# Three instead of two groups of nodes with an early and a late class of gathers, in a sparse graph network of five layers

## The chip, the cores and the metric

The kernel runs on one core of a Trainium2 chip. The metric is device time in microseconds of one execution, lower is better. The core has TensorE (PE, matmuls), VectorE (DVE), ScalarE (ACT), GpSimd (POOL), the queue engine SyncE (SP) and 16 DMA engines. Each engine works through its own instructions in the order in which they are written, and waits on semaphores for the others.

## The reference

Four graph networks run one after the other over the same 8192 nodes with 64 features and the same adjacency matrix (8192 x 8192, int32, on average about four neighbours per node beside the node itself); each is followed by a residual and a layer norm. The first has two attention layers, the second one averages over neighbours, the third and fourth are one attention layer each. So the kernel has five layers, called 0 to 4 here; 2 is the average, all others are attention. Cut to what matters:

```python
x = _layernorm(x + gnn0(x, adj))     # two layers of attention (layers 0, 1), ELU, then a linear map
x = _layernorm(x + gnn1(x, adj))     # mean over neighbours (layer 2), then a linear map
x = _layernorm(x + gnn2(x, adj))     # attention (layer 3)
x = _layernorm(x + gnn3(x, adj))     # attention (layer 4), ELU
# one attention layer:
Wh = h @ W
e = leaky_relu((Wh @ a1)[:, None] + (Wh @ a2)[None, :])
att = softmax(where(adj > 0, e, NEG_INF), axis=1)
out = att @ Wh
```

## The kernel before

The adjacency matrix is read once, in layer 0, and turned into lists of neighbours while it streams in. From then on a layer touches only the edges. The 8192 nodes are 64 tiles of 128 nodes; four tiles are a **group**, so there are 16 groups. The edges of a group stand in **chunks** of 128 edges, one edge per partition. For each chunk POOL issues one indirect DMA (line 583), a gather: it fetches from a table in HBM the row of the neighbour for each of 128 edges, 69 numbers each. POOL makes the descriptors of one gather after the other.

A group of the usual form (`BODY`) has 17 chunks. Its four tiles use 5, 6, 6 and 6 of them, which is 23 **pairs** of a tile and a chunk. The first two groups (`HEADS = 2`) have another form (`HEAD`) with 18 chunks and 31 pairs. In it the edges are split in two classes: the first 14 chunks (`EARLY = 14`) hold edges whose neighbour lies in groups 0 to 12, the last 4 chunks hold those whose neighbour lies in the last three groups (`LAST = 3`). Both classes of each tile need chunks of their own, hence more pairs.

The table that a layer gathers from is made by the layer before, group by group: DVE writes it to SBUF (`take_products`, its last instruction is line 1229), SP stores it (line 477). The store of groups 0 to 12 counts in the semaphore `table_stored`, that of groups 13 to 15 in `last_stored`. POOL's order in a layer is: wait for `table_stored`; the 14 early gathers of group 0, then of group 1; wait for `last_stored`; the 4 late gathers of group 0, then of group 1; then 17 gathers for each of groups 2 to 15. That is 36 gathers of heads and 238 of bodies, 274 in all. Gathered rows lie in four buffers for bodies (two in `arena`, two in `adjq`, whose space is free once the matrix has been read) and one for each head. Before it gathers a body into a buffer, POOL waits in `buffer_free` until the group four places before has been summed (`sum_mm`).

What the other engines do with a gathered group g of an attention layer, one turn, is one chain: DVE spreads the scores (line 1592, waits for all gathers of the group); PE multiplies them (line 795) and turns the matrices (line 880); DVE takes the row maxima (lines 1610 to 1638); ACT takes exponentials and scales one 128 x 128 matrix for each pair (line 1063), which it may start only when PE has summed group g - 1 (`sum_mm`), for there is one buffer of these matrices; PE sums, two float32 matmul records for each pair (line 815). DVE then normalizes, and PE and DVE make group g's row block of the next table one or two turns later. PE's and DVE's turn order is fixed in `turn_of`: PE's scores of group g + 1 stand behind the sums of group g.

The gathers of both classes and of even and odd groups are counted in two semaphores, `gathered0` and `gathered1`, by the parity of the group.

Of the kernel before, what the change touches and what calls it, by code (L numbers as in the profile page):

```python
# [7 lines left out]
F32 = mybir.dt.float32  # L8
# [12 lines left out]
TW = TC + 3  # L21
# [3 lines left out]
NU = NT // UT  # L25
# [27 lines left out]
                for j, (k, e) in enumerate(self.pairs)]  # L53


HEADS = 2
LAST = 3
EARLY = 14
BODY = Form(17, [[(0, 5)], [(3, 9)], [(7, 13)], [(11, 17)]])
# [3 lines left out]
NE = HEAD.chunks  # L63
# [3 lines left out]
def form_of(g):  # L67
    return HEAD if isinstance(g, int) and g < HEADS else BODY
# [6 lines left out]
def chunks_before(g):  # L75
    return g * BODY.chunks + heads_before(g) * (HEAD.chunks - BODY.chunks)
# [7 lines left out]
    return g * BODY.batches + heads_before(g) * (HEAD.batches - BODY.batches)  # L84


BUFFER_CHUNKS = chunks_before(NU) // 2
GW = 586
GB = -(-N // GW)
GTOP = 1024  # L90
# [45 lines left out]
def build(nc, x_in, xt_in, adj_in, blob_in, out):  # L136
# [11 lines left out]
    with ExitStack() as ctx:  # L148
# [3 lines left out]
        def sem(name):  # L152
            return ctx.enter_context(nc.semaphore(name))
# [10 lines left out]
        adjq = sb("adjq", [P, NQ, QC], I32)  # L164
# [5 lines left out]
        def take(n, dt=F32):  # L170
# [59 lines left out]
        rows0b = rows0.bitcast(BF16).rearrange("p (e i h) -> p e i h", i=P, h=2)[:, :, :, 1]  # L230
        fs0 = take(NE * TC).rearrange("p (e c) -> p e c", c=TC)
        feat = take(2 * NE * TW).rearrange("p (a e c) -> p a e c", a=2, c=TW)
        head_feat = adjq[:, :, :].rearrange("p r j -> p (r j)").bitcast(F32)[:, 0:2 * NE * TW].rearrange(
            "p (a e c) -> p a e c", a=2, c=TW)
        more_feat = adjq[:, :, :].rearrange("p r j -> p (r j)").bitcast(F32)[
            :, 2 * NE * TW:2 * (NE + BODY.chunks) * TW].rearrange("p (a e c) -> p a e c", a=2, c=TW)
        rest = HEAD.npair - IN_MAIN
        unused = hid[:, NT // 2 - 2 * UT:, :].rearrange("p t c -> p (t c)")
        rest_rows = unused[:, 0:rest * P]
# [71 lines left out]
        table_stored = sem("table_stored")  # L311
        last_stored = sem("last_stored")
        gathered = [sem("gathered0"), sem("gathered1")]
        st_ready = sem("st_ready")
        q_made = sem("q_made")
        q_ready = sem("q_ready")
# [125 lines left out]
            late = isinstance(g, int) and g >= NGR - LAST  # L442
            return (last_stored, LAST * 16) if late else (table_stored, (NGR - LAST) * 16)

        def all_gathered(l, i):

            return i * (16 * BODY.chunks) + (l * BUFFER_CHUNKS + HEAD.chunks) * 16

        def feat_of(l, g, f):

# [78 lines left out]
        def _(pool):  # L529
# [46 lines left out]

            def gather(l, g, chunks):

                b = g % 2
                rows = tables[l % 2] if l == 0 or chunks.stop > EARLY else tables[l % 2][0:OLD_ROWS, :]  # L580
                for e in chunks:
                    at = chunks_before(g) + e
                    pool.indirect_dma_start(feat_of(l, g, g % 4)[:, e, :], None, rows,  # L583
                                            bass.IndirectOffsetOnAxis(ap=idx[:, at:at + 1], axis=0)).then_inc(gathered[b], 16)

            def buffer_free(l, g):

                pool.wait_ge(gathered[g % 2], (l * BUFFER_CHUNKS + (g // 2) * BODY.chunks + 1) * 16)
                if l == 0 or g >= HEADS + 4:
                    used_in, user = l, g - (2 if l == 0 else 4)  # L590
                elif l == 1:
                    used_in, user = 0, NGR - 2 + g % 2
                else:
                    used_in, user = l - 1, g - 4 + (NGR if g < 4 + HEADS else 0)
                if used_in == 0:
                    pool.wait_ge(fs_ready, user + 1)
                else:
                    pool.wait_ge(sum_mm, used_in * NGR + user + 1)
                pool.sem_inc(waited_pool, 1)
# [3 lines left out]
            pool.wait_ge(last_stored, 16 * LAST)  # L603
            for g in range(NGR):
                pool.wait_ge(lists_ready, g + 1)
                if g >= HEADS:
                    buffer_free(0, g)
                gather(0, g, range(form_of(g).chunks))
            pool.wait_ge(flag_ready, 1)
            dense = pool.value_load(flag[0:1, 0:1])  # L610
            for l in range(1, NL):
                with pool.If(dense):
                    pool.nop()
                with pool.Else():
                    pool.wait_ge(table_stored, 16 * (NGR - LAST) * (l + 1))
                    for g in range(HEADS):
                        pool.wait_ge(gathered[g % 2], l * BUFFER_CHUNKS * 16)
                        gather(l, g, range(EARLY))
                    pool.wait_ge(last_stored, 16 * LAST * (l + 1))
                    for g in range(HEADS):  # L620
                        gather(l, g, range(EARLY, HEAD.chunks))
                    for g in range(HEADS, NGR):
                        buffer_free(l, g)
                        gather(l, g, range(BODY.chunks))

        @block.tensor
        def _(pe):
# [238 lines left out]
            def sparse(l):  # L866
                gat = SLOPE[l] is not None
                banks = [0, 1]


                def turned_rows(g, b):

                    pe.wait_ge(st_ready, g + (l * NGR + 1))
                    for c in range(form_of(g).batches):
                        m = batches_before(g) + ((gats_before(l) - 1) * batches_before(NGR) + c)
                        if not (isinstance(m, int) and m < len(banks)):
                            pe.wait_ge(mb_copied, m + (1 - len(banks)))
                        pe.matmul(ps[:, banks[c % len(banks)], 0:1], st[:, b, c * BATCH, :], identb[:, 0:1], start=True, stop=True)
                        for j in range(c * BATCH, min((c + 1) * BATCH, form_of(g).npair)):
                            mm = pe.transpose(ps[:, banks[c % len(banks)], :].bitcast(BF16)[:, (j - c * BATCH) * P:(j - c * BATCH + 1) * P],  # L880
                                              st[:, b, j, :], identb)
                        mm.then_inc(mt_turned, 1)

                def turn_of(g, i, f):
                    b = f % 2
                    last_products = l == 1 and isinstance(g, int) and g >= NGR - 1
                    if last_products and g == NGR + 1:
                        turn(2, g - 2, b, Sparse)
                        product(2, g - 2, b, Sparse)
                    if last_products and g != NGR:  # L890
                        turn(3, g - 3, 1 - b, Sparse)
                        product(3, g - 3, 1 - b, Sparse)
                    if gat and has(g):
                        gn = g + (gats_before(l) * NGR + 1)
                        pe.wait_ge(q_ready, gn)
                        slot_values(form_of(g), lambda j: st[:, b, j, :], 4)

                    early = last_products and g != NGR
                    if l == 1 and has(g - 3) and not early:
                        turn(3, g - 3, 1 - b, Sparse)  # L900
                    if gat and has(g):
                        turned_rows(g, b)
                    follows = l < NL - 1 and has(g - 2) and not (last_products and g == NGR + 1)
                    if follows:
                        turn(AFTER[l][0], g - 2, b, Sparse)
                    if l == 1 and has(g - 3) and not early:
                        product(3, g - 3, 1 - b, Sparse)
                    if gat and has(g):
                        pe.wait_ge(mb_copied, batches_before(g) + ((gats_before(l) - 1) * batches_before(NGR) + form_of(g).batches))
                        pe.wait_ge(um_ready, gn)  # L910
                        own_to_edges(form_of(g), lambda j: mb[:, j * P:(j + 1) * P])
                    if follows:
                        product(AFTER[l][0], g - 2, b, Sparse)
                    if has(g):
                        if not gat:
                            pe.wait_ge(gathered[b], all_gathered(l, i))
                            if has(g - 1):
                                pe.wait_ge(sum_used, g + sum(k < l for k in range(NL) if k not in ELUS) * NGR)

                        def tile_ready(k):  # L920
                            pe.wait_ge(stf_ready, g * UT + ((l - 1) * NGR * UT + k + 1))
                        sums(form_of(g), lambda j: stf[:, j, :], lambda e: feat_of(l, g, f)[:, e, 0:TC], tile_ready)
                pipelined(pe, turn_of, PE_LAG[l])
# [230 lines left out]
        def _(dve):  # L1154
# [431 lines left out]
            def edge_scores(l, g, i, f):  # L1586

                dve.wait_ge(q_made, g + (gats_before(l) * NGR + 1))
                dve.wait_ge(gathered[f % 2], all_gathered(l, i))
                c = form_of(g).chunks  # L1590
                all4 = [P, c, SLOTS, 3]
                dve.tensor_tensor(qv[:, 0:c, :, :], q[:, 0:c, :].unsqueeze(3).to_broadcast(all4),  # L1592
                                  feat_of(l, g, f)[:, :, C + 2:C + 5].unsqueeze(2).to_broadcast(all4),
                                  ALU.mult).then_inc(q_ready, 1)
# [255 lines left out]
```

## Time and profile before

| | |
|---|---|
| median of 3 runs | 2292.16 us (2284.58 to 2292.63) |
| profiled execution, device time | 2286.8 us |
| its span, first to last instruction | 2285.0 us |
| PE, DVE, POOL, ACT busy | 1624.0, 1604.0, 1366.0, 1152.1 us |
| POOL, gathers of line 583 | 682 of 992 ns and 688 of 976 ns mean |

The profile's page gives busy time, not what bounds the program. A busy POOL is one that makes the descriptors of a gather; the data lands later. The matrix streams in up to about 750 us, with the DMA engines full (nine tenths or more in the first 13 of 40 slices); after that they are at one or two tenths, and what remains is work of the engines. The layers can be told apart in the trace by POOL's gathers, 274 to a layer. Layer 1's begin at 809.3 us, layer 2's at 1185.8, layer 3's at 1545.3 and layer 4's at 1895.9 us.

### The profile page before, as it was taken

Reading aid. Unit: us, or ns where it says so; the run is one execution under the profiler, and the core shown is the slowest. Engines: PE = TensorE matmul, PEld = TensorE weight load, DVE = VectorE, ACT = ScalarE, POOL = GpSimd, SP = SyncE. Lnnn points to the kernel's source line nnn. Section 1 sums busy time; section 2 is a strip of 40 time slices with the busy share of each in tenths; the row PEclk is TensorE's granted clock in tenths of the full one; section 3 lists DMA queues with packets and bytes.
Section 4 is the critical chain, followed back from the end, with each engine's and each line's share of the span. In section 5 each row is a group of like instructions: output and inputs, shape, how many; then the busy total and the mean of one; then the engine's idle time right before and its main releaser. Section 6 shows DMA issues by size and latency. Waiting matters only on the chain.

```text
span 2285.0 us, 40260 instructions
## 1 busy us (share of the span) xinstructions
PE 1624.0 (71%) x12236; PEld 1343.3 (59%) x12236; DVE 1604.0 (70%) x7023; ACT 1152.1 (50%) x2215; POOL 1366.0 (60%) x1420
## 2 busy tenths in 40 slices
PE   4666787777777547887885766564887876777765
PEld 3334454455445437877875765563887775777765
DVE  2677888888888744888875635534687876577775
ACT  4676777777776005565552221121555543555553
POOL 3023443442443567777755777777777776777773
PEclk9777887878788555666655555555555555555555
DMA  9999999999997121222211222222222222222221
GB/s 356 362 403 354 413 401 404 406 404 398 411 407 290 22 34 29 34 37 33 36 28 30 36 33 37 36 34 37 31 37 37 36 34 36 31 35 37 35 35 20
DMA packets 131921, 337.51 MB, mean 148 GB/s; under 512 B 76749, under 2 KB 76749, under 8 KB 98734
## 3 DMA queue, kind: packets, MB, share of 16 engines
q1 hardware_dynamic: 87552, 281.86, 31.7%
q0 software_dynamic: 43840, 48.49, 13.6%
q10 hardware_dynamic: 302, 4.55, 0.7%
q8 instruction: 92, 1.51, 0.3%
q14 instruction: 135, 1.11, 0.2%
HBM read 321.38 MB, written 13.40 MB: 147 GB/s over the span
## 4 chain that ended last, share of the span: by engine, by line
POOL 34%; DMA 24%; issue 16%; PE 15%; DVE 6%; ACT 5%; POOLq 0%; DVEq 0%; ACTq 0%; SPq 0%
DMA adjq<-adj 21%; POOL adjq L583 19%; POOL arena L583 15%; PE ps L815 8%; ACT arena L1034 2%; PE ps L659 2%; ACT arena L1063 2%; PE ps L756 1%; PE ps L673 1%; DMA table<-tab 1%; ACT arena L1046 1%; PE ps L795 1%; DMA adjq<-table,arena 1%; DMA arena<-table,arena 1%; PE ps L880 1%
## 5 line engine op out<-in xcount | busy, mean ns | idle before, releaser
L583 POOL DMA_INDIRECT arena<-table,arena x682 | 676.6, 992 | 633.2 <-DVE arena L1450 298.6
L583 POOL DMA_INDIRECT adjq<-table,arena x688 | 671.6, 976 | 251.3 <-issue 207.6
L1034 ACT ACTIVATE arena<-adjq 128x2048 bf16<-128x2048 int32 x256 | 488.9, 1910 | 199.6 <-DMA adjq<-adj 185.0
L815 PE MATMUL ps<-adjq,arena 128*128 128x66 f32 x1968 | 428.6, 420 | 139.1 <-ACT arena L1063 80.5
L815 PEld LDWEIGHTS ps<-adjq,arena 128*128 128x128 f32 x1968 | 420.6, 330 | 146.4 <-ACT arena L1063 85.5
L815 PE MATMUL ps<-arena 128*128 128x66 f32 x1836 | 338.6, 373 | 86.9 <-ACT arena L1063 43.5
L815 PEld LDWEIGHTS ps<-arena 128*128 128x128 f32 x1836 | 331.9, 285 | 93.8 <-ACT arena L1063 47.0
L1559 DVE TENSOR_SCALAR arena<-arena 128x128 bf16<-128x128 bf16 x1536 | 372.9, 277 | 3.6 <-issue 3.4
L1063 ACT ACTIVATE arena<-arena 128x128 f32<-128x128 bf16 x1152 | 341.7, 387 | 4.5
L756 PE MATMUL ps<-arena 128*128 128x512 bf16 (+2 forms) x1792 | 319.3, 349 | 0.0
L1046 ACT ACTIVATE arena<-ps 128x1024 bf16<-128x1024 bf16 (+1 forms) x150 | 140.1, 986 | 288.0 <-PE ps L880 285.4
L756 PEld LDWEIGHTS ps<-arena 128*128 128x128 bf16 x1792 | 144.8, 116 | 178.3 <-issue 121.6
L673 PE MATMUL ps<-w,xt 65*128 65x130 f32 (+1 forms) x640 | 126.6, 360 | 66.3 <-issue 38.7
L795 PE MATMUL ps<-arena 128*128 128x48 bf16 x1518 | 70.5, 212 | 143.9 <-DVE arena L1592 143.9
L1662 DVE TENSOR_TENSOR arena<-ps,arena 128x4 f32<-128x4 f32 x80 | 12.8, 160 | 215.1 <-PE ps L815 215.1
L967 ACT ACTIVATE xt<-ps 64x512 f32<-64x512 f32 x80 | 47.1, 588 | 226.0 <-PE ps L659 226.0
L673 PEld LDWEIGHTS ps<-w,xt 65*128 65x128 f32 x640 | 110.1, 259 | 81.6 <-issue 51.8
L795 PEld LDWEIGHTS ps<-arena 128*128 128x128 bf16 x1518 | 69.7, 120 | 148.1 <-DVE arena L1592 80.9
L1056 ACT ACTIVATE arena<-arena 128x768 f32<-128x768 bf16 (+2 forms) x64 | 50.1, 832 | 191.1 <-PE ps L815 156.7
L880 PE MATMUL ps<-arena 128*128 128x128 bf16 x1152 | 123.7, 283 | 0.0
L659 PE MATMUL ps<-ident,arena 128*64 128x128 f32 x400 | 97.4, 370 | 17.4 <-ACT arena L960 17.4
L880 PEld LDWEIGHTS ps<-arena 128*128 128x128 bf16 x1152 | 102.5, 131 | 0.7
(194 smaller groups left out, 2069.1 us busy)
## 6 DMA issues: line engine op xcount, KB each, us to landing
adjq<-adj SPq DMA_DIRECT2D x256, 1024.0 KB, 8.8
table<-tab SPq DMA_DIRECT2D x80, 138.0 KB, 3.4
adjq<-table,arena POOLq DMA_INDIRECT x688
arena<-table,arena POOLq DMA_INDIRECT x682
arena<-x_turned ACTq DMA_DIRECT2D x1, 2048.0 KB, 18.4
nodes<-x ACTq DMA_DIRECT2D x1, 2048.0 KB, 25.2
result<-nodes SPq DMA_DIRECT2D x16, 128.0 KB, 2.3
w<-weights ACTq DMA_DIRECT2D x1, 346.8 KB
```

Source lines behind the costliest of these rows:

```text
L583: pool.indirect_dma_start(feat_of(l, g, g % 4)[:, e, :], None, rows, bass.IndirectOffsetOnAxis(ap=idx[:, at:at + 1], axis=0)).then_inc(gat ...
L659: mm = pe.transpose(o, rows, ident[:, :]) if k else pe.matmul(o, rows, ident[:, :], start=True, stop=True)
L673: mm = pe.matmul(o, xt[:, buffer_of(n, b), k * P:(k + 1) * P], rhs, start=True, stop=True)
L756: mm = pe.matmul(ps[:, 2 * b + h, 0:n], sid[:, k, :], ab[:, b, k * GW + lo:k * GW + lo + n], start=False, stop=(k == GB - 1))
L795: mm = pe.matmul(ps[:, bank, k * SLOTS * 3:(k + 1) * SLOTS * 3], row(j), qv[:, e, :, :].rearrange("p s r -> p (s r)"), start=first, stop=last)
L815: mm = pe.matmul(ps[:, 6, k * TC:(k + 1) * TC], row(j), edges(e), start=first, stop=last)
L880: mm = pe.transpose(ps[:, banks[c % len(banks)], :].bitcast(BF16)[:, (j - c * BATCH) * P:(j - c * BATCH + 1) * P], st[:, b, j, :], identb)
L1034: act.activation(ab[:, b, r * QC:(r + 1) * QC], adjq[:, r, :], ACT.Copy, accum_out=rs[:, bass.ds(t, 1), r]).then_inc(converted, 1)
L1046: act.activation(mb[:, at:at + n], ps[:, banks[c % len(banks)], :].bitcast(BF16)[:, 0:n], ACT.Copy).then_inc(mb_copied, 1)
L1056: act.activation(stf[:, es, :], st[:, b, es, :], ACT.Copy).then_inc(stf_ready, 1)
L1063: o = act.activation(stf[:, j, :], st[:, b, j, :], ACT.Copy, scale=we[:, e:e + 1])
L1559: o = dve.tensor_scalar(st[:, b, e, :], iotab, rowi[:, bass.ds(pairs_before(g) + e, 1)], None, ALU.is_equal)
```

## The change

`HEADS` goes from 2 to 3: group 2 takes the `HEAD` form too, with 18 chunks and 31 pairs instead of 17 and 23. It gets a third buffer for gathered rows in `adjq`. Gathers of heads no longer count in the two semaphores by parity; each head has its own (`head_gathered0` to `2`). Whoever waits for a group's gathers takes semaphore and count from `all_gathered`. Early gathers are issued for three groups, then comes the wait for `last_stored`, then the late gathers of three groups.

```diff
--- before.py
+++ after.py
@@ -53,7 +53,7 @@
                 for j, (k, e) in enumerate(self.pairs)]
 
 
-HEADS = 2
+HEADS = 3
 LAST = 3
 EARLY = 14
 BODY = Form(17, [[(0, 5)], [(3, 9)], [(7, 13)], [(11, 17)]])
@@ -84,7 +84,8 @@
     return g * BODY.batches + heads_before(g) * (HEAD.batches - BODY.batches)
 
 
-BUFFER_CHUNKS = chunks_before(NU) // 2
+FIRST_BODY = [HEADS + HEADS % 2, HEADS + 1 - HEADS % 2]
+BODIES = [(NU - f + 1) // 2 for f in FIRST_BODY]
 GW = 586
 GB = -(-N // GW)
 GTOP = 1024
@@ -230,10 +231,10 @@
         rows0b = rows0.bitcast(BF16).rearrange("p (e i h) -> p e i h", i=P, h=2)[:, :, :, 1]
         fs0 = take(NE * TC).rearrange("p (e c) -> p e c", c=TC)
         feat = take(2 * NE * TW).rearrange("p (a e c) -> p a e c", a=2, c=TW)
-        head_feat = adjq[:, :, :].rearrange("p r j -> p (r j)").bitcast(F32)[:, 0:2 * NE * TW].rearrange(
-            "p (a e c) -> p a e c", a=2, c=TW)
+        head_feat = adjq[:, :, :].rearrange("p r j -> p (r j)").bitcast(F32)[:, 0:HEADS * NE * TW].rearrange(
+            "p (a e c) -> p a e c", a=HEADS, c=TW)
         more_feat = adjq[:, :, :].rearrange("p r j -> p (r j)").bitcast(F32)[
-            :, 2 * NE * TW:2 * (NE + BODY.chunks) * TW].rearrange("p (a e c) -> p a e c", a=2, c=TW)
+            :, HEADS * NE * TW:(HEADS * NE + 2 * BODY.chunks) * TW].rearrange("p (a e c) -> p a e c", a=2, c=TW)
         rest = HEAD.npair - IN_MAIN
         unused = hid[:, NT // 2 - 2 * UT:, :].rearrange("p t c -> p (t c)")
         rest_rows = unused[:, 0:rest * P]
@@ -311,6 +312,7 @@
         table_stored = sem("table_stored")
         last_stored = sem("last_stored")
         gathered = [sem("gathered0"), sem("gathered1")]
+        head_gathered = [sem(f"head_gathered{g}") for g in range(HEADS)]
         st_ready = sem("st_ready")
         q_made = sem("q_made")
         q_ready = sem("q_ready")
@@ -442,9 +444,12 @@
             late = isinstance(g, int) and g >= NGR - LAST
             return (last_stored, LAST * 16) if late else (table_stored, (NGR - LAST) * 16)
 
-        def all_gathered(l, i):
-
-            return i * (16 * BODY.chunks) + (l * BUFFER_CHUNKS + HEAD.chunks) * 16
+        def all_gathered(l, g, i, f):
+
+            if form_of(g) is HEAD:
+                return head_gathered[g], (l + 1) * HEAD.chunks * 16
+            of_body = 16 * BODY.chunks
+            return gathered[f % 2], i * of_body + (l * BODIES[f % 2] - FIRST_BODY[f % 2] // 2 + 1) * of_body
 
         def feat_of(l, g, f):
 
@@ -576,16 +581,18 @@
 
             def gather(l, g, chunks):
 
-                b = g % 2
+                done = head_gathered[g] if form_of(g) is HEAD else gathered[g % 2]
                 rows = tables[l % 2] if l == 0 or chunks.stop > EARLY else tables[l % 2][0:OLD_ROWS, :]
                 for e in chunks:
                     at = chunks_before(g) + e
                     pool.indirect_dma_start(feat_of(l, g, g % 4)[:, e, :], None, rows,
-                                            bass.IndirectOffsetOnAxis(ap=idx[:, at:at + 1], axis=0)).then_inc(gathered[b], 16)
+                                            bass.IndirectOffsetOnAxis(ap=idx[:, at:at + 1], axis=0)).then_inc(done, 16)
 
             def buffer_free(l, g):
 
-                pool.wait_ge(gathered[g % 2], (l * BUFFER_CHUNKS + (g // 2) * BODY.chunks + 1) * 16)
+                if g - 2 < HEADS and l > 0:
+                    pool.wait_ge(gathered[g % 2], l * BODIES[g % 2] * BODY.chunks * 16)
+                pool.wait_ge(*all_gathered(l, g - 2, g // 2 - 1, g % 2))
                 if l == 0 or g >= HEADS + 4:
                     used_in, user = l, g - (2 if l == 0 else 4)
                 elif l == 1:
@@ -603,7 +610,7 @@
             pool.wait_ge(last_stored, 16 * LAST)
             for g in range(NGR):
                 pool.wait_ge(lists_ready, g + 1)
-                if g >= HEADS:
+                if g >= 2:
                     buffer_free(0, g)
                 gather(0, g, range(form_of(g).chunks))
             pool.wait_ge(flag_ready, 1)
@@ -614,7 +621,7 @@
                 with pool.Else():
                     pool.wait_ge(table_stored, 16 * (NGR - LAST) * (l + 1))
                     for g in range(HEADS):
-                        pool.wait_ge(gathered[g % 2], l * BUFFER_CHUNKS * 16)
+                        pool.wait_ge(head_gathered[g], l * HEAD.chunks * 16)
                         gather(l, g, range(EARLY))
                     pool.wait_ge(last_stored, 16 * LAST * (l + 1))
                     for g in range(HEADS):
@@ -913,7 +920,7 @@
                         product(AFTER[l][0], g - 2, b, Sparse)
                     if has(g):
                         if not gat:
-                            pe.wait_ge(gathered[b], all_gathered(l, i))
+                            pe.wait_ge(*all_gathered(l, g, i, f))
                             if has(g - 1):
                                 pe.wait_ge(sum_used, g + sum(k < l for k in range(NL) if k not in ELUS) * NGR)
 
@@ -1586,7 +1593,7 @@
             def edge_scores(l, g, i, f):
 
                 dve.wait_ge(q_made, g + (gats_before(l) * NGR + 1))
-                dve.wait_ge(gathered[f % 2], all_gathered(l, i))
+                dve.wait_ge(*all_gathered(l, g, i, f))
                 c = form_of(g).chunks
                 all4 = [P, c, SLOTS, 3]
                 dve.tensor_tensor(qv[:, 0:c, :, :], q[:, 0:c, :].unsqueeze(3).to_broadcast(all4),
```

POOL at the start of layer 1, before. `table_stored` and `last_stored` are the stores of the table's first 13 and last 3 groups; `x13` is a run of 13 gathers.

```order
L583 DMA adjq<-table,arena 128x69 [waits gathered0,table_stored]
L583 DMA adjq<-table,arena 128x69 x13
L583 DMA adjq<-table,arena 128x69 [waits gathered1]
L583 DMA adjq<-table,arena 128x69 x13
L583 DMA adjq<-table,arena 128x69 [waits last_stored]
L583 DMA adjq<-table,arena 128x69 x7
L583 DMA adjq<-table,arena 128x69 [waits gathered0,fs_ready]
L583 DMA adjq<-table,arena 128x69 x16
L583 DMA adjq<-table,arena 128x69 [waits gathered1,fs_ready]
L583 DMA adjq<-table,arena 128x69 x16
```

And the same place now:

```order
L588 DMA adjq<-table,arena 128x69 [waits head_gathered0,table_stored]
L588 DMA adjq<-table,arena 128x69 x13
L588 DMA adjq<-table,arena 128x69 [waits head_gathered1]
L588 DMA adjq<-table,arena 128x69 x13
L588 DMA adjq<-table,arena 128x69 [waits head_gathered2]
L588 DMA adjq<-table,arena 128x69 x13
L588 DMA adjq<-table,arena 128x69 [waits last_stored]
L588 DMA adjq<-table,arena 128x69 x11
L588 DMA adjq<-table,arena 128x69 [waits fs_ready,gathered1,head_gathered1]
L588 DMA adjq<-table,arena 128x69 x16
L588 DMA arena<-table,arena 128x69 [waits fs_ready,gathered0,head_gathered2]
L588 DMA arena<-table,arena 128x69 x16
```

The wait for `last_stored` has moved behind the 42nd gather of the layer from behind the 28th, and 12 late gathers follow it instead of 8. Group 0 is complete with the 46th gather instead of the 32nd.

ACT in layer 1, the turn of group 2, before (L1046 copies turned matrices, L1063 scales one matrix for each pair):

```order
L1046 ACTIVATE arena<-ps 128x1024 [waits mt_turned] x2
L1046 ACTIVATE arena<-ps 128x896 [waits mt_turned]
L967 ACTIVATE xt<-ps 64x512 [waits proj_done,t_turned]
L971 ACTIVATE arena<-arena 128x256 [waits elu_in]
L976 ACTIVATE arena<-arena 128x4 [waits self_in]
L982 ACTIVATE arena<-arena 128x17 [waits edge_in]
L1063 ACTIVATE arena<-arena 128x128 [waits edge_exp,sum_mm]
L1063 ACTIVATE arena<-arena 128x128 x22
```

And now (the line numbers are 7 higher):

```order
L1053 ACTIVATE arena<-ps 128x1024 [waits mt_turned] x3
L1053 ACTIVATE arena<-ps 128x896 [waits mt_turned]
L974 ACTIVATE xt<-ps 64x512 [waits proj_done,t_turned]
L978 ACTIVATE arena<-arena 128x256 [waits elu_in]
L983 ACTIVATE arena<-arena 128x4 [waits self_in]
L989 ACTIVATE arena<-arena 128x18 [waits edge_in]
L1070 ACTIVATE arena<-arena 128x128 [waits edge_exp,sum_mm]
L1070 ACTIVATE arena<-arena 128x128 x30
```

The turn of group 2 has one more copy of a batch of eight matrices and eight more scaled matrices. In the turns of the other groups nothing moved.

## Rows read from the trace of the kernel before

**Rows 1.** The page's chain that ended last, shares by engine.

```profile
POOL 34%; DMA 24%; issue 16%; PE 15%; DVE 6%; ACT 5%; POOLq 0%; DVEq 0%; ACTq 0%; SPq 0%
```

**Rows 2.** Stretches: length; busy PE, PEld, DVE, ACT, POOL; PE clock, DMA share, GB/s.

```profile
193.00:236.00 43.00, 33.22 (x310) 21.26 (x311) 38.37 (x122) 32.18 (x35) 20.36 (x21) 0.88 1.00 387
1545.00:1896.00 351.00, 269.78 (x2093) 250.71 (x2093) 247.99 (x1267) 171.45 (x469) 267.19 (x275) 0.57 0.23 35
1896.00:2285.00 389.00, 263.40 (x2128) 249.83 (x2127) 267.51 (x1327) 184.89 (x515) 267.27 (x274) 0.55 0.20 33
```

**Rows 3.** Timeline of POOL's gathers: start, duration, line, operation, idle before.

```profile
809.26 0.94 POOL L583 DMA_INDIRECT adjq<-table,arena  x1 [0.30 <-issue]
...
851.82 0.94 POOL L583 DMA_INDIRECT adjq<-table,arena  x1 [6.59 <-DMA table<-tab]
...
1185.78 0.95 POOL L583 DMA_INDIRECT adjq<-table,arena  x1 [17.74 <-DMA table<-tab]
...
1220.18 0.95 POOL L583 DMA_INDIRECT adjq<-table,arena  x1 [0.30 <-issue]
...
1234.14 0.95 POOL L583 DMA_INDIRECT adjq<-table,arena  x1 [13.01 <-DMA table<-tab]
...
1267.38 0.95 POOL L583 DMA_INDIRECT adjq<-table,arena  x1 [0.30 <-issue]
...
1580.34 0.95 POOL L583 DMA_INDIRECT adjq<-table,arena  x1 [0.30 <-issue]
...
1895.91 0.95 POOL L583 DMA_INDIRECT adjq<-table,arena  x1 [0.30 <-issue]
...
1936.95 0.95 POOL L583 DMA_INDIRECT adjq<-table,arena  x1 [5.48 <-DMA table<-tab]
...
1970.58 1.16 POOL L583 DMA_INDIRECT adjq<-table,arena  x1 [0.30 <-issue]
...
2250.73 0.94 POOL L583 DMA_INDIRECT adjq<-table,arena  x1 [0.30 <-issue]
```

**Rows 4.** Timeline of PE, sums of one group each, layers 3 and 4.

```profile
1599.65 13.49 PE L815 MATMUL ps<-adjq,arena 128*128 128x66 f32 x62 [3.42 <-ACT arena L1063]
...
1623.33 13.49 PE L815 MATMUL ps<-adjq,arena 128*128 128x66 f32 x62 [3.43 <-ACT arena L1063]
...
1645.65 10.08 PE L815 MATMUL ps<-adjq,arena 128*128 128x66 f32 x46 [1.38 <-ACT arena L1063]
...
1823.73 10.08 PE L815 MATMUL ps<-adjq,arena 128*128 128x66 f32 x46 [1.19 <-ACT arena L1063]
...
1908.52 10.08 PE L815 MATMUL ps<-adjq,arena 128*128 128x66 f32 x46 [0.94 <-ACT arena L1063]
...
2022.06 10.08 PE L815 MATMUL ps<-adjq,arena 128*128 128x66 f32 x46 [3.36 <-ACT arena L1063]
...
2158.39 10.08 PE L815 MATMUL ps<-adjq,arena 128*128 128x66 f32 x46 [3.37 <-ACT arena L1063]
...
2264.37 10.08 PE L815 MATMUL ps<-adjq,arena 128*128 128x66 f32 x46 [3.13 <-ACT arena L1063]
```

**Rows 5.** Timeline of DVE, spread scores of groups 14, 13 and 11, layers 1, 3, 4.

```profile
1152.40 1.00 DVE L1592 TENSOR_TENSOR arena<-arena,adjq 128x816 bf16<-128x816 bf16 x1
...
1853.75 1.01 DVE L1592 TENSOR_TENSOR arena<-arena 128x816 bf16<-128x816 bf16 x1 [4.79 <-DMA arena<-table,arena]
...
2166.64 1.01 DVE L1592 TENSOR_TENSOR arena<-arena,adjq 128x816 bf16<-128x816 bf16 x1 [2.61 <-DMA adjq<-table,arena]
```

**Rows 6.** Timeline of ACT, scaled matrices of a head and of a body.

```profile
1597.73 9.16 ACT L1063 ACTIVATE arena<-arena 128x128 f32<-128x128 bf16 x31
...
1662.82 6.83 ACT L1063 ACTIVATE arena<-arena 128x128 f32<-128x128 bf16 x23
```

**Rows 7.** Timeline of DVE, last instruction of a table's row block, layers 1 and 3.

```profile
1182.40 0.17 DVE L1229 TENSOR_TENSOR tab<-tab 128x4 f32<-128x4 f32 x1
...
1824.57 0.16 DVE L1229 TENSOR_TENSOR tab<-tab  x1
```

## Prediction

> **What bounds the kernel now.** I read the shares of the chain first, then the busy time of stretches, then POOL's gathers one by one where a layer begins, and last PE's sums of each group, because the first two alone mislead here. The chain that ended last gives POOL 34%, twice PE [rows 1]; in the stretches of layers 3 and 4 POOL is busy 267 us of 351 and of 389, level with PE (270 and 263) and above DVE (248 and 268) [rows 2]. POOL looks like the limit. A gather follows the one before after 1.27 us (28 in 35.4 us, from 1185.78 to the end of the one at 1220.18; 0.3 us of each is issue). What holds POOL up is seen where a layer begins [rows 3]: the wait for `last_stored` idles it 6.6 us in layer 1 (851.82), 13.0 in layer 2 (1234.14), 5.5 in layer 4 (1936.95) and nothing in layer 3 (1580.34). Layer 2 also waits 17.7 us for `table_stored` (1185.78).
>
> The sums show the second limit [rows 4]. In layer 4 they begin for group 3 at 2022.06 and for group 10 at 2158.39: 7 turns, 19.5 us each, less than the 17 x 1.27 = 21.6 us that POOL takes for a body. From group 2 to 11 in layer 3 it is 178.1 us, 19.8 a turn. If POOL fed these turns they would take 21.6. They don't, since the heads come in one bunch and the other engines start with a backlog. They work it off at about 2 us a group; DVE first waits for a gather at group 13 in layer 3 and group 11 in layer 4, and in layer 1 not even at group 14 [rows 5]. Up to there a layer is a serial chain of PE, DVE and ACT turns that began when **head 0 was complete**, and POOL is ahead of it. In layer 2, which has no scores, POOL alone sets the pace.
>
> **The change, term by term.** Two things count: head 0 is complete later, and the turn of group 2 is longer.
>
> *Head 0.* 14 more early gathers stand before the wait for `last_stored`, 14 x 1.27 = 17.8 us. They fill the wait, but what they exceed it by delays group 0's four late gathers, and with them the first turn.
>
> *Group 2's turn.* The sums of the heads in layer 3 end at 1613.1 and 1636.8, those of group 2 at 1655.7 [rows 4]: a head's turn takes 23.7 us, a body's 18.9, so 4.8 more. It is in the chain: PE's sums 13.5 against 10.1, ACT's scaled matrices 9.2 against 6.8 [rows 6], a fourth batch to copy. The trace has no third head in a row, nor a head while the products of an earlier group are made. Bounds: 0, if these hide it, to 9.6, twice the row. I take 4.8, the nearest row.
>
> *Layer 0.* Group 2's lists cost DVE more links and wider masks while the matrix streams in. DVE is busy 38.4 of 43 us there, DMA share 1.00 [rows 2]: the stream covers it. Even if all of DVE's turn grew by 8 pairs on 23 (13.4 us), 4.6 idle in this turn and as much in the next leave 4. Bounds 0 to 4; I take 0, as DVE may lag and catch up.
>
> *Semaphores.* The waits on `head_gathered` ask for gathers of the layer before, or for a head four or more gathers back, as now; nothing new queues behind them. Cost 0. The third buffer only moves addresses.
>
> Now layer by layer, each time by its row of before [rows 3, 4].
>
> Layer 1: without its wait the first late gather would have stood at 851.82 - 6.6 = 845.2; plus 17.8 is 863.0, so 11.2 late. Plus 4.8: the chain ends **16.0 late**. POOL's saved 6.6 us is worth nothing, since POOL isn't waited for.
>
> Layer 2: its first gather hangs on the table block of group 12 (ready 1182.40, gather 1185.78 [rows 7, 3]), so it moves by 16.0 to 1201.8. The first late gather comes at 1234.14 - 13.0 + 16.0 + 17.8 = 1255.0; `last_stored` is there at 1250.1, so the wait of 13.0 is gone. 12 late gathers take 15.4 (26 in 33.2 us from 1234.14 to 1267.38): gather 55 of the layer is at 1270.4 instead of 1267.4. Plus one gather more, 1.3: layer 2 ends **4.3 late**. The 13.0 saved paid for most of what layer 1 lost.
>
> Layer 3: nothing was waited for, so the late gathers are 4.3 + 17.8 = 22.1 late. Plus 4.8 is 26.9. Group 11's sums end at 1833.8 + 26.9 = 1860.7, and four more turns of 19.5 bring group 15 to 1938.7. Before it ended at 1918.6, held up by gathers for its last three groups: **20.1 late**. POOL itself would end at about 1901 (1895.9 + 4.3 + 1.3).
>
> Layer 4: its first gather waits for the block of group 12 again. Where the chain ran unhindered, group 9's block was ready 9.2 us before group 11's sums ended (1824.6, 1833.8 [rows 7, 4]); so group 12's is ready at 1938.7 - 19.5 - 9.2 = 1910.0, and with 3.4 to the gather POOL starts at 1913.4, a new wait of 12 us. 42 gathers take 53.5: first late gather 1966.9, **30.0 late**. `last_stored` is no matter (18.4 after the last sums, 1957.1). Plus 4.8: 34.8. Group 10's sums end at 2168.5 + 34.8 = 2203.3; five turns more of 19.5 give 2300.8 for group 15, before 2274.4: **26.4 late**. POOL alone would bring it 30.0 - 17.8 (the gathers moved ahead) + 1.3 = 13 late, so the chain sets the end.
>
> The profiled execution took 2286.8 (span 2285.0); with 26.4 that is 2313.2. The median of the runs is 5.4 above it, 2292.16, which gives 2318.6. I take 2316, between the two.
>
> **The rivals.**
>
> *POOL is the limit throughout* (the other side). If the chain had slack in all of layers 1, 3 and 4, a late head 0 would cost nothing and filled waits would count: layer 2 saves 13.0, less 1.3 for the extra one, 11.7. Layer 3 adds 1.3. Layer 4 saves 5.5, less 1.3. Together 14.6: 2272.2, or 2277.6 by the median. For it speaks POOL's share [rows 1]; against it the 19.5 us turns and the missing DMA waits [rows 4, 5]. It decides if a turn of compute can take clearly under 17 us. The Trainium skill says the like (Perfetto Trace Analysis, Identifying the Most-Contended Engine, and Optimization Strategy): optimize the engine with the highest occupancy, and start what its gaps wait for sooner. By that rule this would be the outcome; the turns tell me that the gaps to look at are those of the chain.
>
> *POOL catches up.* Layer 1 loses its 16.0, but the last turns of layers 3 and 4 run faster than 19.5, so that POOL sets their ends. Then layer 2 ends 4.3 late, layer 3 5.6; layer 4's 42 gathers from 1901.5 end at 1955.0, gather 55 is at 1970.4 as before, and the end is 1.3 late: 2288, or 2293.5 by the median. For it: POOL did set the last groups' pace. Against it: it has to make good 20 to 27 us in 13 turns. Anything between this and my sum is possible if turns are a little under 19.5; at 18.5 the sum is 9 less.
>
> *Heads cost twice.* If a third head's turn costs 9.6 more than a body's, and layer 0 stalls the stream by 4, three layers lose 4.8 each and the start 4: 18.4 more, 2331.6, or 2337.
>
> **How the numbers follow.** My forecast has a chance of 0.62, POOL catches up 0.16, heads cost twice 0.13, POOL the limit throughout 0.09. What this kernel can tell from no change is about 0.5%, 11.5 us: under 2280.7 is faster, over 2303.6 slower. Faster 0.09 is the first rival. Same is 0.16, the second. Slower 0.75 is the rest. The range goes from 2293, the second rival's time, to 2330, part of the way to the third.
>
> **What would show it.** Right: POOL's idle before the first late gather gone in all layers; in layer 1 that gather at about 863; the first gathers of layer 2 near 1202 and of layer 4 near 1913 with a wait for a table store; head turns of 23 to 24 us three times in layers 1, 3 and 4; DVE with hardly a wait for gathers in layers 3 and 4 after group 3. The steps are wrong if turns shorten when the backlog lasts, if layer 4's first gather follows layer 3's last without a wait, or if layer 1's gathers begin later than 809.3.

## The result, and the profile after

The changed kernel takes 2312.91 us (median of 4 runs, 2311.71 to 2316.79), the kernel before 2290.16 us over four runs. The ratio is 1.0107, with a 95% interval of 1.0094 to 1.012: it is slower by 1.07%, 23 to 24.5 us (the medians lie 22.8 us apart). The profiled execution took 2311.71 us, its span is 2310.0 us; before it was 2286.8 and 2285.0.

The timeline of POOL after the change, same columns as [rows 3]. The rows are the first gather of layer 1 and its first late gather; the same two of layer 2; the first late gather of layer 3; the first and the first late of layer 4; and the last of all.

```profile
815.64 0.94 POOL L588 DMA_INDIRECT adjq<-table,arena  x1 [0.30 <-issue]
...
869.68 0.94 POOL L588 DMA_INDIRECT adjq<-table,arena  x1 [0.30 <-issue]
...
1209.74 0.94 POOL L588 DMA_INDIRECT adjq<-table,arena  x1 [40.47 <-DMA table<-tab]
...
1262.62 0.96 POOL L588 DMA_INDIRECT adjq<-table,arena  x1 [0.30 <-issue]
...
1608.41 0.94 POOL L588 DMA_INDIRECT adjq<-table,arena  x1 [0.30 <-issue]
...
1914.86 0.94 POOL L588 DMA_INDIRECT adjq<-table,arena  x1 [8.95 <-DMA table<-tab]
...
1967.44 0.94 POOL L588 DMA_INDIRECT adjq<-table,arena  x1 [0.30 <-issue]
...
2266.21 0.94 POOL L588 DMA_INDIRECT adjq<-table,arena  x1 [0.30 <-issue]
```

The waits for `last_stored` that stood in [rows 3], 6.59, 13.01 and 5.48 us, are all gone. What came in their place are longer waits for the store of groups 0 to 12: 40.5 us at the start of layer 2, where it was 17.7, and 8.95 at the start of layer 4, where there was none. The list of POOL's waits tells it in one line (us in total, times, longest):

```profile
POOL adjq L588 <- DMA table<-tab: 49.4, 2, 40.5
```

Before, this line had four waits, 42.8 us in all. The change made POOL wait more. And the last gather, at 2266.2, is now 33 us ahead of the last group's normalization; before it was 23.8 us ahead (2250.7, [rows 3], against 2274.5).

The timeline of PE in layer 3 after, the sums of groups 0 to 3 and of 15, to be read beside [rows 4]:

```profile
1627.93 13.50 PE L822 MATMUL ps<-adjq,arena 128*128 128x66 f32 x62 [3.42 <-ACT arena L1070]
1651.76 13.49 PE L822 MATMUL ps<-adjq,arena 128*128 128x66 f32 x62 [3.46 <-ACT arena L1070]
1675.50 13.49 PE L822 MATMUL ps<-adjq,arena 128*128 128x66 f32 x62 [2.43 <-ACT arena L1070]
1697.95 10.08 PE L822 MATMUL ps<-adjq,arena 128*128 128x66 f32 x46 [1.18 <-ACT arena L1070]
...
1929.84 10.08 PE L822 MATMUL ps<-adjq,arena 128*128 128x66 f32 x46 [1.44 <-ACT arena L1070]
```

The ends of the three heads are 23.8 and 23.7 us apart, the next body ends 19.0 later (1688.99, 1708.03). Group 2's turn is 4.8 us longer than its 18.9 of before. In layer 4 DVE's spread scores waited 15.15 us for the gathers of group 0, and for those of no other group up to the end. (The trace puts 2.9 us of idle time before group 8's, at 2144.0, down to a gather too, but the last gather of that group was made at 2113.3; the kernel before has an idle time of 3.2 us at the same place, put down to issue.) The spread scores of groups 0, 11 and 15 read:

```profile
1974.84 1.06 DVE L1599 TENSOR_TENSOR arena<-arena,adjq 128x864 bf16<-128x864 bf16 x1 [15.15 <-DMA adjq<-table,arena]
...
2199.81 1.00 DVE L1599 TENSOR_TENSOR arena<-arena,adjq 128x816 bf16<-128x816 bf16 x1
...
2275.26 1.00 DVE L1599 TENSOR_TENSOR arena<-arena,adjq 128x816 bf16<-128x816 bf16 x1
```

Where group 11 still waited 2.6 us in [rows 5], there is no wait. The gathers are all there in time; the chain isn't.

### The profile page after: what moved, and what is told of

The parts are those of the page before. It is cut to its first block and busy times, and to the rows that moved or that the text cites. A ratio compares the mean times of both kernels' runs of the same rounds, so it can differ in the third digit from the quotient of the medians.

```text
span 2310.0 us, 40678 instructions
## 1 busy us (share of the span) xinstructions
PE 1632.0 (71%) x12368; PEld 1366.2 (59%) x12431; DVE 1614.2 (70%) x7074; ACT 1159.0 (50%) x2242; POOL 1369.0 (59%) x1425
## 5 line engine op out<-in xcount | busy, mean ns | idle before, releaser
L822 PE MATMUL ps<-adjq,arena 128*128 128x66 f32 x2032 | 443.6, 422 | 132.1 <-ACT arena L1070 79.2
L822 PEld LDWEIGHTS ps<-adjq,arena 128*128 128x128 f32 x2032 | 436.6, 332 | 138.5 <-ACT arena L1070 83.6
L1566 DVE TENSOR_SCALAR arena<-arena 128x128 bf16<-128x128 bf16 x1568 | 378.4, 278 | 4.2 <-issue 4.2
L1070 ACT ACTIVATE arena<-arena 128x128 f32<-128x128 bf16 x1176 | 348.6, 387 | 5.1 <-ACT arena L989 0.9
L763 PE MATMUL ps<-arena 128*128 128x512 bf16 (+2 forms) x1729 | 307.6, 348 | 14.8 <-issue 14.4
L763 PEld LDWEIGHTS ps<-arena 128*128 128x128 bf16 x1792 | 147.1, 117 | 182.9 <-issue 129.9
L802 PEld LDWEIGHTS ps<-arena 128*128 128x128 bf16 x1541 | 72.2, 121 | 160.7 <-DVE arena L1599 97.2
L680 PEld LDWEIGHTS ps<-w,xt 65*128 65x128 f32 x640 | 112.1, 263 | 73.2 <-issue 42.8
L1063 ACT ACTIVATE arena<-arena 128x768 f32<-128x768 bf16 (+2 forms) x64 | 51.0, 846 | 184.8 <-PE ps L822 119.0
L759 PE MATMUL ps<-arena 2*128 2x512 bf16 (+1 forms) x128 | 35.6, 369 | 95.8 <-DVE arena L1313 95.8
## 6 DMA issues: line engine op xcount, KB each, us to landing
arena<-x_turned ACTq DMA_DIRECT2D x1, 2048.0 KB, 18.3
```

The source lines that it names most:

```text
L680: mm = pe.matmul(o, xt[:, buffer_of(n, b), k * P:(k + 1) * P], rhs, start=True, stop=True)
L763: mm = pe.matmul(ps[:, 2 * b + h, 0:n], sid[:, k, :], ab[:, b, k * GW + lo:k * GW + lo + n], start=False, stop=(k == GB - 1))
L802: mm = pe.matmul(ps[:, bank, k * SLOTS * 3:(k + 1) * SLOTS * 3], row(j), qv[:, e, :, :].rearrange("p s r -> p (s r)"), start=first, stop=last)
L822: mm = pe.matmul(ps[:, 6, k * TC:(k + 1) * TC], row(j), edges(e), start=first, stop=last)
L1063: act.activation(stf[:, es, :], st[:, b, es, :], ACT.Copy).then_inc(stf_ready, 1)
L1070: o = act.activation(stf[:, j, :], st[:, b, j, :], ACT.Copy, scale=we[:, e:e + 1])
```

## The experiments

Theory 1 says that layers 1, 3 and 4 are limited by the chain of turns that begins when group 0 is complete. It has two rivals: that POOL's gathers are the limit, and that the form of group 2 (or the finer semaphores) costs, not the order. The experiments ran on three chips. The kernel before takes 2283.9 us on the one of the kernels with group 2 behind, the order changed in layer 1 alone, one head and the filled wait; 2283.0 us on the one of the next four (semaphores alone, order changed in the other layers, and the two with fewer gathers); and 2287.6 us on the one of the last. Each ratio is against the kernel before on the same chip, so ratios are compared, not times.

### The semaphores alone

```diff
 # in the changed kernel
-HEADS = 3
+HEADS = 2
```

> Only the second part of the change: the gathers of each head are counted in a semaphore of its own, HEADS stays 2. Theory 1: no cost, within 0.2% of the kernel before (ratio 0.998 to 1.002). Rival (the finer counting adds waits on POOL that hold gathers up, a part of the 1.07%): ratio 1.003 or more.

Measured: 2283.1 us, ratio 1.0000 (0.9989 to 1.001). Counting each head's gathers in a semaphore of its own costs nothing that shows, 0.1% at most. All of the loss comes from the third head.

### Group 2 behind groups 0 and 1

```diff
-                    for g in range(HEADS):
+                    for g in range(2):
                         pool.wait_ge(head_gathered[g], l * HEAD.chunks * 16)
                         gather(l, g, range(EARLY))
+                    pool.wait_ge(head_gathered[2], l * HEAD.chunks * 16)
+                    gather(l, 2, range(ahead))        # ahead = 0
                     pool.wait_ge(last_stored, 16 * LAST * (l + 1))
-                    for g in range(HEADS):
+                    for g in range(2):
                         gather(l, g, range(EARLY, HEAD.chunks))
+                    gather(l, 2, range(ahead, EARLY))
+                    gather(l, 2, range(EARLY, HEAD.chunks))
```

> Three groups keep the two classes, but group 2's 18 gathers are all issued behind the late gathers of groups 0 and 1, so group 0 is complete as early as in the kernel before. Theory 1 (the chain of PE, DVE and ACT turns that begins with group 0's late gathers limits layers 1, 3 and 4): the waits of POOL for last_stored are back (about 6, 13 and 5 us in layers 1, 2, 4) and yet it is faster than the changed kernel by about 12 us: layer 1 loses only the longer turn (4.8) and about 1 in layer 0, each later layer 1.3 for the extra gather; 2300 us, 10 over the kernel before. Rival (POOL's gathers are the limit and filled waits count): slower than the changed kernel by the reopened waits, 2330 us or more.

Measured: 2298.95 us, ratio 1.0065 (1.0052 to 1.0078). The timeline of POOL, first late gathers of layers 1, 2 and 4:

```profile
851.73 0.95 POOL L588 DMA_INDIRECT adjq<-table,arena  x1 [6.79 <-DMA table<-tab]
...
1239.85 0.94 POOL L588 DMA_INDIRECT adjq<-table,arena  x1 [13.54 <-DMA table<-tab]
...
1946.33 0.95 POOL L588 DMA_INDIRECT adjq<-table,arena  x1 [5.66 <-DMA table<-tab]
```

All three waits are back, 26 us of POOL's time, with the same instructions otherwise, and the kernel is faster than the changed one by 0.4%, about 10 us, where the rival wanted it slower. That fells the theory that POOL limits all of this kernel. Not all of the 10 us belongs to the order, though: from layer 1's first gather to the end of the span this kernel takes 1488.1 us, the changed one 1494.4 and 1495.6 in its two profiles, so 6 to 8 us; the rest stands ahead of layer 1 and is taken up under the last experiment. What stays, 0.65% or 15 us over the kernel before, is the price of a third head without any use of it; I had expected 10. From layer 1's first gather on it is 10 to 12 us (1488.1 against 1475.7 of the kernel before and 1478.0 of the one with the semaphores alone, single profiles from other chips), so that part was right, and the rest, 3 to 5 us by this difference, is layer 0's, where I had put 1.

### The order changed in one part of the layers

The same edit with `ahead = [0, EARLY, 0, 0, 0][l]`:

> All 14 early gathers of group 2 stand ahead of the wait for last_stored in layer 1 alone; in layers 2 to 4 group 2 comes behind the late gathers of groups 0 and 1. Theory 1: group 0's late gathers of layer 1 are 11.2 us later than where group 2 stands behind in all layers, and this passes to the end undiminished: 2311 us, 11 more than that kernel. Rival (the later layers take it up, since POOL has waits there): the two are within 3 us.

Measured: 2309.08 us, ratio 1.0112 (1.0097 to 1.0127), 0.47% over the last one, 10.1 us by the medians, on the same chip. The timeline of POOL, layer 1's first late gather, which stood at 851.73:

```profile
863.16 0.94 POOL L588 DMA_INDIRECT adjq<-table,arena  x1 [0.30 <-issue]
```

It is 11.4 us later, and the span behind layer 1's first gather is 11.2 us longer. The delay of layer 1 arrives whole at the end. Its complement has `ahead = [0, 0, EARLY, EARLY, EARLY][l]`:

> The complement of the kernel with the changed order in layer 1 alone: all 14 early gathers of group 2 stand ahead of the wait for last_stored in layers 2, 3 and 4, and behind the late gathers of groups 0 and 1 in layer 1. Theory 1: layer 2 saves its 13 us and has no chain to delay; layers 3 and 4 start their chains 17.8 and about 12 us of POOL later than they need to and become limited by it; the sum is 4 us less than with group 2 behind in all layers, 2295, and 14 less than with the changed order in layer 1 alone. Rival (each layer's filled wait counts): 19 us less than with group 2 behind in all layers, 2280.

Measured: 2292.35 us, ratio 1.0047 (1.0031 to 1.0063), so 0.18% or 4 us under the kernel with group 2 behind everywhere, which is less than the two intervals leave uncertain (0.2%), and 0.65% or 15 us under the one with the order changed in layer 1 alone. The timeline of POOL, layer 4's first gather:

```profile
1896.14 1.00 POOL L588 DMA_INDIRECT adjq<-table,arena  x1 [9.90 <-DMA table<-tab]
```

The 13 us saved in layer 2 are there, but layer 3 then began its chain late, and layer 4 waited 9.9 us for the table of it. From layer 1's first gather to the end of the span these kernels take 1488.1 us (group 2 behind), 1499.3 (order in layer 1), 1484.7 (order in the others), and the changed kernel 1494.4 and 1495.6. These are single profiles, but the two parts add up: 1488.1 + 11.2 - 3.4 = 1495.9.

### One head

`HEADS = 1` in the changed kernel; `buffer_free` leaves out its wait for the group two before where there is none.

> One group instead of three has the two classes (18 chunks, 31 pairs), the others 17 and 23. Theory 1: group 0 is complete as early as before and turns are shorter by 4.8, but POOL now idles through the waits in layers 2 to 4 with only 14 gathers to fill them, and the turns wait for each body's gathers (21.6 us) instead of working off a backlog; about 2338 us. Rival (the form of the heads is what costs, not the order): faster than the kernel before by 4.8 us in each of three layers, 2275 us.

Measured: 2342.69 us, ratio 1.0257 (1.0239 to 1.0275), two runs. The sign is as theory 1 said; the size was 59 us over the kernel before on this chip, not 48. The timeline of POOL, the first late gathers of layers 2 to 4:

```profile
1241.24 0.94 POOL L588 DMA_INDIRECT adjq<-table,arena  x1 [30.48 <-DMA table<-tab]
...
1597.68 0.96 POOL L588 DMA_INDIRECT adjq<-table,arena  x1 [12.17 <-DMA table<-tab]
...
1974.32 0.95 POOL L588 DMA_INDIRECT adjq<-table,arena  x1 [22.29 <-DMA table<-tab]
```

With one head the turns are shorter, and the kernel is slower by 2.6%: here POOL is the limit, and from group 3 on the turns in layers 3 and 4 take 20 to 23 us, most of them behind a wait for gathers. So heads are worth having; in this order of gathers two of them balance POOL and chain about right, and the third tips it over. That the form of the heads isn't the whole of the cost follows from this and, more directly, from the kernel with the filled wait below, which has three of them.

### Fewer gathers in layers 3 and 4

```diff
+def gathers_of(l):
+    return BODY.chunks - (3 if l >= 3 else 0)
...
-                        gather(l, g, range(BODY.chunks))
+                        gather(l, g, range(gathers_of(l)))
```

The counts of `all_gathered` and `buffer_free` follow, and a body still reads the whole table. In the changed kernel:

> The changed kernel, but in layers 3 and 4 each group of the usual form has 14 instead of 17 gathers (3 chunks keep old rows, part of the output is therefore not computed); the work of PE, DVE and ACT is the same. POOL has 13 x 3 x 1.27 = 49.5 us less in each of the two layers. Theory 1 (the chain limits these layers): the sums of group 15 in layers 3 and 4 end as before this edit, within 3 us; time within 4 us of the changed kernel, about 2308 on this chip. Rival (POOL limits): 99 us less, 2209.

Measured: 2301.89 us, ratio 1.0087 (1.0063 to 1.0112), two runs. With two heads:

> The same cut of gathers in the kernel with two heads (with the heads' gathers counted in semaphores of their own): 14 x 3 gathers less in each of layers 3 and 4, 53 us of POOL each; part of the output is not computed. Theory 1: only the last groups of each of the two layers, for which the chain waited for gathers, come earlier, about 10 us in each: 20 us less than the kernel before, 2264. Rival (POOL limits): 107 us less, 2177.

Measured: 2258.84 us, ratio 0.9899 (0.9873 to 0.9925), two runs. The last gather and DVE's first instruction behind the last group's sums, in the kernel with three heads:

```profile
2229.05 0.94 POOL L593 DMA_INDIRECT adjq<-table,arena  x1 [0.30 <-issue]
```

```profile
2287.16 0.16 DVE L1674 TENSOR_TENSOR arena<-ps,arena 128x4 f32<-128x4 f32 x1 [5.78 <-PE ps L827]
```

POOL was relieved of 99 us and is now done 58 us ahead, and the kernel gained 0.2%, 5 us, which the intervals (0.13% and 0.25%) don't tell from nothing. The trace shows about 2.5 us of it behind the first sums of layer 1 (892.7 to 2287.2; in the changed kernel 902.5 to 2299.4). The 2308 expected of it was missed by 6 us; what the trace doesn't show behind layer 1's first sums lies ahead of them, in an earlier start of layer 1. The kernel with two heads gained 1.0%, 23 us, for 107 us less of POOL: the last groups of layers 3 and 4 and no more. Its groups 13 to 15 in layer 3 take 18.6 to 18.7 us a turn, without a wait, where they had taken 22.0 to 22.9 with two heads and all gathers. Up to group 12 of layer 3 nothing had moved (1044.0 and 1044.5 us behind layer 1's first gather); at group 15 it was 10.7 us ahead, at group 15 of layer 4 23.3.

### As many early gathers as fit into the wait

The first edit with `ahead = [0, 5, 10, 0, 4][l]`: as many of group 2's early gathers as the waits of [rows 3] hold (6.6, 13.0, 0 and 5.5 us at 1.27).

> As the one before, but of group 2's early gathers 5 in layer 1, 10 in layer 2, none in layer 3 and 4 in layer 4 are issued ahead of the wait for last_stored, as many as fit into the wait that the kernel before shows. Theory 1: group 0 is complete no later than in the kernel before, layer 2 saves 12.7 us and layer 4 5.1; with the costs of the longer turn and the extra gathers 2282 us, 8 under the kernel before. Rival (the position of group 0's late gathers doesn't matter, the form of group 2 does): within 3 us of the changed kernel, 2313.

Measured: 2278.59 us over 12 runs, ratio 0.9975 (0.9965 to 0.9985): 5 to 6 us faster than the kernel before, and faster than all others here that compute everything. The timeline of POOL, first late gathers of layers 2 and 4:

```profile
1239.85 0.94 POOL L588 DMA_INDIRECT adjq<-table,arena  x1 [0.42 <-DMA table<-tab]
...
1931.74 0.95 POOL L588 DMA_INDIRECT adjq<-table,arena  x1 [0.30 <-DMA table<-tab]
```

In layer 2 group 0's late gathers start at the very time at which they start when group 2 stands behind, 1239.85, with 0.4 us of wait instead of 13.5. The changed kernel has the same three heads and is 1.3% slower than this one, so the form of group 2 alone isn't what costs. Of the three ways to place its gathers tried here (all behind, all ahead, as many as the wait holds) only the last makes the third head pay.

### The changed kernel once more

> The changed kernel unaltered, on the chip of the experiments. In its first profile layer 1's gathers began 6.4 us later than before, in four experiments with the same lists for group 2 between 0.3 and 1.8 us earlier. If that was the speed of the adjacency stream, they begin here between 806 and 811 us and the profiled time is about 5 us less than in the first profile at the same distance from there to the end; if it belongs to the changed order, 814 to 817. Ratio to the kernel before 1.009 to 1.012 in either case.

Measured: 2310.74 us, ratio 1.0107 (1.0086 to 1.0128). The ratio came out the same on another chip.

```profile
813.36 0.94 POOL L588 DMA_INDIRECT adjq<-table,arena  x1 [0.30 <-issue]
```

Layer 1's gathers begin between the two bounds. The chip wasn't one of the two of the other experiments, as the expectation had it, and the kernel before is 4 us slower there, so begins must be compared chip by chip:

| chip, by its time of the kernel before | one or two heads | three heads |
|---|---|---|
| 2283.9 us | 805.4 (one) | 809.0, 809.1, 809.3 |
| 2283.0 us | 804.8, 805.3 (two) | 806.1, 807.5 |
| 2287.6 us | none | 813.4 |
| the first pair of profiles | 809.3 (two) | 815.6 |

The changed order isn't what delays the begin: the kernel at 806.1 has it (the changed kernel with fewer gathers in layers 3 and 4). In each row that has both, three heads begin later, by 0.7 to 2.7 us on the second chip, by 3.6 to 4.0 on the first (against one head), by 6.4 in the first pair, each from single profiles. All of it arises while the matrix streams in: from ACT's last converted piece of the matrix to layer 1's first gather it is 81.1 to 81.4 us in all eleven profiles.

## Why the prediction was right, and where it wasn't

The forecast was 26.4 us more on the profiled execution; it was 24.9 (2286.8 to 2311.7). The time of 2316 is 3 us over the median. The mechanism held: the late first group and the longer turn delay layers 1, 3 and 4, and layer 2 gives most of the first delay back. That the sum is within 1.5 us is luck: behind layer 1's first gather it was 7.8 us too large, ahead of it 6.4 us too small. The table takes each point from the first gather of layer 1, so that layer 0 stands by itself:

| point | predicted | measured |
|---|---|---|
| layer 1's first gather | 0 | 6.4 |
| end of layer 1 (first gather of layer 2) | 16.0 | 17.6 |
| last gather of layer 2 | 4.3 | 4.2 |
| first late gather of layer 3 | 22.1 | 21.7 |
| sums of group 15 in layer 3 | 20.1 | 14.9 |
| first gather of layer 4 | 17.5 | 12.6 |
| first late gather of layer 4 | 30.0 | 24.1 |
| sums of group 15 in layer 4 | 26.4 | 18.6 |

- **Head 0 behind 14 more gathers.** In layer 1 the first late gather came 54.0 us after the first of all, before 42.6: 11.5 more, as predicted 11.2. That its delay passes to the end is shown by the kernel with the order changed in layer 1 alone.
- **Group 2's turn.** 4.8 us more was predicted. In layer 3 it took 23.7 against 18.9, in layer 4 23.8 against 19.2, in layer 1 23.9 against 19.4. A third head in a row costs what the second does; neither bound, 0 or 9.6, was near.
- **Layer 2.** It gave back 13.4 of 17.6 us, predicted 11.7 of 16.0.
- **The last turns.** This step missed. I took 19.5 us for the turns that had waited for gathers, from the unhindered turns of [rows 4]. In layer 3 groups 12 to 15 took 18.3, 18.6, 18.8 and 18.7 us, 3.6 us less than 4 x 19.5; in layer 4 the last five took 95.4, 2.1 less than 97.5. The turn of group 8 in layer 3 took 20.8 where it had taken 23.1, another 2.3. The kernel before had a sign of the first: group 12 in layer 3, the last that waited for no gather, took 18.3 (sums ended at 1833.8 and 1852.1), and the average of 19.8 over groups 3 to 11 hid it, with the 23.1 of group 8 in it.
- **Layer 0.** This step missed too. I took 0 with bounds of 0 and 4; the profile has 6.4. Of it 3.7 stood when ACT converted the first piece of tile 8, the first tile of group 2 (119.9 us, before 116.2), 5.2 at tile 14 (195.1 and 189.9), all of it at the last piece (734.5 and 728.1). So more than half was there before there was anything of group 2 to list. On the chips where kernels with fewer and with three heads can be compared, three begin layer 1 later by 0.7 to 4.0 us. What of the 6.4 is the lists and what is the stream itself isn't settled.
- **Layer 4's wait for the table of group 12.** Predicted 12 us, measured 8.95; it is a consequence of the last turns.
- **The rivals.** *POOL the limit throughout* needed turns under 17 us; none was. *POOL catches up* had the right direction in the faster last turns, but they gained 8 us, not 25. Of *heads cost twice* the turn had no part in it; its other half, a start later by 4, did (6.4). Its sum of 2331.6 was further off than mine since the turns cost 4.8.

One reading of the rows was off without weight in the sum: in layer 4 POOL isn't above DVE, the two are level (267.3 and 267.5 us busy [rows 2]).

The Trainium skill (Perfetto Trace Analysis, Identifying the Most-Contended Engine) says to optimize the engine with the highest occupancy first, and to judge TensorE not by its matmuls' busy time but by MFU (the share of its peak rate that it reaches) and by the busy share of its weight loads. In layer 3 that points to POOL, busy 267 of 351 us, with 248 for DVE and 251 for the weight loads [rows 2]. With POOL relieved of a seventh of its gathers in layers 3 and 4, the changed kernel gained 0.2%, not told from nothing, and the kernel with two heads 23 us of 107. These runs don't bear the rule out for the changed kernel, and for the one before only in part: occupancy averages over a layer whose first eleven to thirteen turns were limited by the chain and whose last three to five by POOL.

## What to carry to other kernels

Before you fill an engine's wait with work, look at what stands behind the wait on the same queue and who starts from it: work is free up to the length of the wait, and each microsecond beyond it is a delay of all that hangs on the next instruction. Where a stage hands out its first units in a bunch and the consumer isn't caught up with before its last ones, as in layers 1, 3 and 4 here, completion of the first unit sets the stage's end, not the total of the producer. Measure each wait by stage and fill it by stage (5, 10, 0 and 4 gathers here instead of 14 everywhere): that turned 1.07% slower into 0.25% faster.

## What the runs showed of the hardware

In layer 3 of the changed kernel, turns with the same work took 18.3 to 18.8 us in the last four groups, whose code is written out, and 19.2 to 19.8 us in the groups 4 to 11 of the loop before, but for group 8 with 20.8. In layer 4 it was 18.8 to 19.3 against 19.3 to 19.9, and in layer 1, whose turns take 20.4 to 20.8 but for those of groups 8 and 15, there was no such difference. Group 8 is the first group of the loop's second and last pass. DVE stands idle there before the spread scores in all three attention layers, in the kernel before for 2.8, 5.2 and 3.2 us, put down to issue. Whether the loop is the reason wasn't tried. The begin of layer 1 varied by 11 us between programs and chips (804.8 to 815.6), all of it from the time in which the matrix streams in with the DMA engines full.
